# Epsilon as a third triple of the LayerNorm statistics in a fused two-layer transformer kernel

## The edit

The tile of statistics has nine entries per norm and not six. The third triple holds count 0, mean 0 and a sum of squares of 512 epsilon, set by two memsets behind the first two input norms, for all norms but those of in0. `bn_aggr` reads all three triples, so what it gives as variance is variance plus epsilon, and the 19 additions are gone; GpSimd takes its operand from the result of `bn_aggr`. Two kinds of norm have an epsilon that depends on data: for the mix norms the former `eps_mix` is written, times 512, into the third triples, and for att the former `eps_total`. Attention's centring (L1077) now waits for `bn_aggr` by a semaphore of its own.

```diff
-        stats = sb("stats", [P, len(NORMS), 6])
+        stats = sb("stats", [P, len(NORMS), 9])
...
             def root(*norm):
                 e = NORM[norm]
-                pool.wait_ge(var_ready, roots(e))
-                G.tensor_tensor(rstd[:, e:e + 1], var_eps[:, e:e + 1], minus_half[:], ALU.pow).then_inc(rstd_ready, 1)
+                pool.wait_ge(aggr_done, e + 1)
+                G.tensor_tensor(rstd[:, e:e + 1], mv[:, e, 1:2], minus_half[:], ALU.pow).then_inc(rstd_ready, 1)
...
-            def norm(name, t, src, meanwhile=lambda: None, eps=EPS):
+            def norm(name, t, src, meanwhile=lambda: None):
                 e = NORM[name, t]
-                V.bn_stats(stats[:, e], src).then_inc(stats_done, 1)
+                V.bn_stats(stats[:, e, 0:6], src).then_inc(stats_done, 1)
                 meanwhile()
                 dve.wait_ge(stats_done, e + 1)
-                V.bn_aggr(mv[:, e], stats[:, e]).then_inc(aggr_done, 1)
-                if name == "in0":
-                    return
-                dve.wait_ge(aggr_done, e + 1)
-                V.tensor_scalar(var_eps[:, e:e + 1], mv[:, e, 1:2], eps, None, ALU.add).then_inc(var_ready, 1)
+                V.bn_aggr(mv[:, e], stats[:, e, 0:6 if name == "in0" else 9]).then_inc(aggr_done, 1)
...
+            V.memset(stats[:, TT:, 6:8], 0.0).then_inc(no_count_set, 1)
+            V.memset(stats[:, TT:, 8:9], D * EPS).then_inc(eps_set, 1)
...
-            V.tensor_scalar(eps_mix[:], mv[:, e:e + TT, 1], EPS, EPS, ALU.add, ALU.mult).then_inc(eps_mix_ready, 1)
+            dve.wait_ge(no_count_set, 1)
+            dve.wait_ge(eps_set, 1)
+            V.tensor_scalar(stats[:, TT:3 * TT, 8].rearrange("p (h n) -> p h n", h=2)[:, :, 0:2],
+                            mv[:, e:e + TT, 1].rearrange("p (h t) -> p h t", h=2), EPS, D * EPS,
+                            ALU.add, ALU.mult).then_inc(eps_mix_ready, 1)
...
-            V.tensor_scalar(eps_total[:], row_total[:], row_total[:], EPS,
+            e = NORM["att", 0]
+            V.tensor_scalar(stats[:, e, 8:9], row_total[:], row_total[:], D * EPS,
                             ALU.mult, ALU.mult).then_inc(eps_scaled, 1)
...
-            norm("att", 0, acc[:, 1], eps=eps_total[:])
-            e = NORM["att", 0]
+            norm("att", 0, acc[:, 1])
+            dve.wait_ge(aggr_done, e + 1)
             V.tensor_scalar(y[:, 1], acc[:, 1], mv[:, e, 0:1], None, ALU.subtract).then_inc(att_centred, 1)
```

More of the change, by code:

```diff
@@ L186, in build_two_layers @@
         bo_hi, bo_lo = g_hi[:, 0], g_lo[:, 0]
-        stats = sb("stats", [P, len(NORMS), 6])
+        stats = sb("stats", [P, len(NORMS), 9])
         mv = sb("mv", [P, len(NORMS), 2])
-        var_eps = sb("var_eps", [P, len(NORMS)])
         rstd = sb("rstd", [P, len(NORMS)])
@@ L196, in build_two_layers @@
         row_total = sb("row_total", [P, 1])
-        eps_mix = sb("eps_mix", [P, TT])
-        eps_total = sb("eps_total", [P, 1])
         diag_hi, diag_lo = qT_hi, qT_lo
@@ L225, in build_two_layers @@
         d_loaded = [sem(f"d_loaded{r}") for r in range(NR)]
-        zeros_set, half_set, ident_bf_ready = sems("zeros_set half_set ident_bf_ready")
-        stats_done, aggr_done, var_ready, rstd_ready, neg_mr_ready, x_shifted = sems(
-            "stats_done aggr_done var_ready rstd_ready neg_mr_ready x_shifted")
+        zeros_set, half_set, ident_bf_ready, no_count_set, eps_set = sems(
+            "zeros_set half_set ident_bf_ready no_count_set eps_set")
+        stats_done, aggr_done, rstd_ready, neg_mr_ready, x_shifted = sems(
+            "stats_done aggr_done rstd_ready neg_mr_ready x_shifted")
         in_shift_ready, neg_mean_ready, mean_own_ready, att_centred, silu1_scale_ready = sems(
@@ L830, in result_norm @@
                     dve.wait_ge(eps_mix_ready, 1)
-                norm(name, t, acc[:, t], meanwhile, eps_mix[:, t:t + 1] if name == "mix" else EPS)
+                norm(name, t, acc[:, t], meanwhile)
             def result_norms(name, first, half):
```

## The program it belongs to

```python
def _layernorm(x, axis=-1, eps=1e-05):
    m = jnp.mean(x, axis=axis, keepdims=True)
    v = jnp.var(x, axis=axis, keepdims=True)
    return (x - m) / jnp.sqrt(v + eps)

x = x + _layernorm(_L0_attn_ref(_layernorm(x), weight, mask))          # block-masked 512 x 512 product
x = x + _layernorm(_L0_ffn_ref(_layernorm(x), gate, up, down, biases)) # SwiGLU, inner width 1376
x = x + _layernorm(_L1_attn_ref(_layernorm(x), Wqkv, bqkv, Wo, bo))    # one head of 128
x = x + _layernorm(_L1_ffn_ref(_layernorm(x), gate, up, down))         # quantised SwiGLU, output truncated to int8
```

## Where the time went without the edit

| | before |
|---|---|
| time, median of 3 runs (lowest, highest) | 177.36 us (176.87, 177.81) |
| the profiled execution: its own time | 176.71 us |
| its span, slowest core (all cores) | 174.7 us (173.1 to 174.7) |
| busy, share of the span: TensorE matmuls | 160.3 us, 92% |
| VectorE | 127.8 us, 73% |
| ScalarE | 88.8 us, 51% |
| GpSimd | 63.2 us, 36% |
| chain that ended last: TensorE, issue, DMA, VectorE | 68%, 15%, 5%, 4% |

### One profiled run, no edit

One profiled execution on the slowest core, in us unless ns is written; L12 is line 12 of the kernel. 1 busy time (PEld: TensorE's weight loads), 2 busy tenths in 40 slices (PEclk: granted clock), 3 DMA queues, 4 the chain that ended last, 5 costly groups with the idle time before them and its releaser, 6 DMA issues.

```text
span 174.7 us, 2918 instructions; the slowest of 8 cores (173.1 to 174.7 us)
## 1 busy us (share of the span) xinstructions
PE 160.3 (92%) x1029; PEld 140.1 (80%) x1029; DVE 127.8 (73%) x255; ACT 88.8 (51%) x157; POOL 63.2 (36%) x67
## 2 busy tenths in 40 slices
PE   7757999999999999999999999999999999999820
PEld 7646776999999888888888999999799878798820
DVE  0497498885977637297895757388798798999783
ACT  3604367546655652448364335424478875542511
POOL 2019059771344748165280345521230731000001
PEclk9995899999999999999999999999999999999985
DMA  5996886324075403999979444350000001000001
GB/s 142 187 320 209 244 284 187 83 113 120 2 251 181 173 0 15 349 251 299 289 275 293 108 127 165 122 184 0 2 0 0 6 0 44 20 0 0 0 0 60
DMA packets 9518, 22.28 MB, mean 128 GB/s; under 512 B 1568, under 2 KB 1952, under 8 KB 9504
## 3 DMA queue, kind: packets, MB, share of 16 engines
q1 hardware_dynamic: 9360, 22.04, 41.8%
q10 hardware_dynamic: 144, 0.07, 0.1%
HBM read 21.84 MB, written 0.26 MB: 127 GB/s over the span
## 4 chain that ended last, share of the span: by engine, by line
PE 68%; issue 15%; DMA 5%; DVE 4%; ACT 2%; SPq 1%; POOL 1%; POOLq 0%; DVEq 0%
PE ring L1194 13%; PE ring L1191 13%; PE ring L1190 13%; PE acc L1182 6%; PE acc L1183 6%; PE acc L1184 5%; DMA raw_gu<-w_mix_dram 5%; PE acc L1229 3%; PE acc L1201 2%; PE acc L1246 2%; PE acc L1236 1%; DVE stats L779 1%; SPq L403 1%; ACT y L603 1%; PE acc L1194 1%
## 5 line engine op out<-in xcount | busy, mean ns | idle before, releaser
L446 POOL TENSOR_TENSOR wgu_lo<-raw_gu,wgu_hi 128x512 fp32r<-128x512 f32 x18 | 29.1, 1619 | 35.5 <-ACT wgu_hi L552 35.4
L1191 PE MATMUL ring<-xT_hi,wgu_lo 128*128 128x256 f32 (+1 forms) x120 | 35.6, 318 | 0.0
L1190 PE MATMUL ring<-xT_hi,wgu_hi 128*128 128x256 f32 (+1 forms) x120 | 35.6, 318 | 0.0
L440 POOL TENSOR_TENSOR rstd<-var_eps,minus_half 128x1 f32<-128x1 f32 x19 | 10.8, 571 | 51.4 <-DVE var_eps L786 51.3
L1190 PEld LDWEIGHTS ring<-xT_hi,wgu_hi 128*128 128x128 f32 x120 | 22.8, 190 | 2.1 <-ACT xT_hi L546 0.2
L1191 PEld LDWEIGHTS ring<-xT_hi,wgu_lo 128*128 128x128 f32 x120 | 22.8, 190 | 1.9
L581 ACT CAST g_hi<-y 128x256 fp32r<-128x256 f32 (+2 forms) x17 | 8.0, 470 | 30.9 <-DVE y L933 30.9
L1194 PE MATMUL ring<-xT_lo,wgu_hi 128*128 128x256 f32 (+1 forms) x120 | 23.5, 318 | 0.0
L849 DVE TENSOR_TENSOR wgu_lo<-raw_gu,wgu_hi 128x512 fp32r<-128x512 f32 x17 | 17.1, 1007 | 7.8 <-ACT wgu_hi L552 7.8
L552 ACT CAST wgu_hi<-raw_gu 128x1024 fp32r<-128x1024 f32 x20 | 20.8, 1047 | 2.5 <-DMA raw_gu<-ffn_gu_dram 2.5
L869 DVE TENSOR_TENSOR wd_lo<-raw_d,wd_hi 128x512 fp32r<-128x512 f32 x16 | 20.7, 1300 | 0.0
(11 more groups left out here) (215 smaller groups left out, 350.9 us busy)
## 6 DMA issues: line engine op xcount, KB each, us to landing
raw_gu<-ffn_gu_dram SPq DMA_DIRECT2D x22, 512.0 KB, 4.7
raw_d<-ffn_d_dram SPq DMA_DIRECT2D x22, 256.0 KB, 5.1
x<-x_in_dram SPq DMA_DIRECT2D x4, 256.0 KB, 6.2
raw_gu<-mask_dram SPq DMA_DIRECT2D x4, 256.0 KB, 7.4
raw_gu<-w_mix_dram SPq DMA_DIRECT2D x4, 256.0 KB, 8.8
raw_gu<-w_qkv_dram SPq DMA_DIRECT2D x1, 768.0 KB, 5.4
bo<-b_o_dram SPq DMA_DIRECT2D x1, 256.0 KB, 2.9
raw_gu<-w_o_dram SPq DMA_DIRECT2D x1, 256.0 KB, 5.8
```

The source lines that it names most:

```text
L440: G.tensor_tensor(rstd[:, e:e + 1], var_eps[:, e:e + 1], minus_half[:], ALU.pow).then_inc(rstd_ready, 1)
L446: G.tensor_tensor(lo[:, 0].rearrange("p k m -> p (k m)"), raw_gu[:, r, 0:KC * P], f32(hi[:, 0].rearrange("p k m -> p (k m)")), ALU.subtrac ...
L1190: nc.tensor.matmul(dst, w[0], m[0], start=start and q == 0, stop=False)
L1191: nc.tensor.matmul(dst, w[late], m[1 - late], start=False, stop=False)
```

## Forecast, written ahead of the run

The prediction took TensorE, 92% busy, as the bound nearly everywhere around the change. Gains of 0.1, 0.13 and 0.06 us summed to about 0.3 us, giving 177.0 us, between 176.3 and 177.7.

## Timing with the edit

Change in run time: -0.59%.

| | before | after |
|---|---|---|
| time, median of 20 runs each (lowest, highest) | 177.62 us (175.75, 193.98) | 176.1 us (175.03, 177.62) |
| ratio after to before, 95% interval | | 0.9941 (0.9919 to 0.9963) |
| spans of the eight cores, profiled execution | 173.1 to 174.7 us | 171.9 to 175.8 us |

What follows compares the result with a forecast made beforehand.

Steps and rivals of the forecast that it cites:

- the list of places: Where TensorE or the program's end waits for a norm: two waits between 120 and 145 us, 0.3 us each, and the end.
- the first norms (mix, in1): First transpose's input ready before TensorE's idle matmuls end, next tile hanging on ScalarE's copies: an earlier norm gains nothing.
- the shift of in2's second tile: First of TensorE's two norm waits between 120 and 145 us: the shift stands behind one addition, worth about 0.1 us.
- attention's centring: Second norm wait of TensorE between 120 and 145 us: centring, and all behind it, comes about 0.13 us earlier.
- in3's scale: Before the last feed-forward part: the scale comes 0.2 us earlier, but TensorE runs ahead on four banks, so nothing gained.
- at the end 0.06 us are left: Final norm: root starts 0.23 us earlier, but ScalarE's centring ends at 171.45, last operation started at 171.55; about 0.06 us gained.
- `bn_aggr` gets up to 0.01 us longer: Cost on VectorE: each statistics aggregation over nine entries takes up to 0.01 us longer.
- the memsets cost nothing: Two memsets on VectorE run while it waits for loads, so they cost nothing.

## Afterwards

### Why the direction was right and the size was not

The change takes 19 additions of one column each from VectorE, and from ahead of each root on GpSimd, by letting `bn_aggr` give variance plus epsilon. Forecast were 0.3 us less, 177.0 us for 177.36, with a chance of 0.70 for a change within 0.5%. Measured was 0.59% less (0.4% to 0.8%), or 1.05 us, which is 176.3 us for 177.36, at the lower edge of the forecast range of 176.3 to 177.7. Of the 1.05 us, 0.85 are seen on all eight cores in the stretch from the first result norm to the last operation of VectorE. **The main cause: the additions stood on chains that TensorE waits for at more places than the forecast counted, two of which the profile lists under no wait and one under a wait 19 us later. With the additions kept on VectorE in a tile that nobody reads, the stretch took 149.13 us, between 149.59 before and 148.75 after: earlier roots give 0.46 us, and VectorE's own time 0.38 us on top of them.**

The norms are named by what they normalise: mix and ffn0 the results of the first two parts, in1 and in2 the inputs of the second and third part (four tiles each), att attention's result, in3 the input of the last feed-forward part, ffn1 the final result. A root is the power -1/2 that GpSimd takes of variance plus epsilon; a shift is the mean times the root, negated, which ScalarE needs for y, the normalised input that TensorE transposes.

- The forecast said that TensorE is the bound at 92% busy, and that an addition counts only where TensorE or the end waits for a norm. The rule held. What failed was the list of places.
- It said that in the first norms (mix, in1) the input is ready before TensorE's idle matmuls end, that the next tile hangs on ScalarE's copies, and that TensorE works without a wait from 32 to 122 us: nothing. This step failed. With the additions back for mix and in1 alone 0.23 us were lost. The transposes of in1's tiles 2 and 3 took 1.25 us before and 1.04 after; ScalarE's y for the second of these tiles ended 0.53 us after they had begun, and its first transpose started 0.05 us behind that end. The profile lists no wait there: the ends of matmuls are modelled, and the modelled end of the transpose before (40.13 us) lies behind the start of the next (40.12 us). In1's first transposes are the same case: the last idle matmul started at 25.85 us and ended by the profile at 26.07, the transposes started at 26.03, and what they followed was y, which ended at 25.98; after the change they followed it by as much and came 0.08 us earlier.
- It said that the shift of in2's second tile is worth 0.1 us. This term was mis-sized. The additions of ffn0 and in2 together cost 0.27 us when put back alone. At the shift itself the gain was 0.20 us; there ScalarE's copy ahead of y now ends at 122.02 us, as late as the shift (122.01). A further 0.06 us lie behind, up to attention's norm. Between the starts of the addition and of the shift lie 0.07 us, but the addition also waited for `bn_aggr` to end: from the start of `bn_aggr` to the start of the shift it was 0.29 us before and 0.11 after.
- It said that attention's centring comes 0.13 us earlier, and all behind it with it. The size was near, 0.17 us, but the path was not the whole one. Before, the residual followed the root (over at 141.07 us) and not the centring: with the additions kept on VectorE and the root alone earlier, 0.05 us were gained, and the rest came when the centring moved too.
- It said that in3's scale comes 0.2 us earlier, but that TensorE runs ahead on four banks: nothing. This step failed, and it was the largest miss of a single addition. With the addition back for in3 alone, the last feed-forward part took 25.33 us and not 25.14. TensorE is ahead there, but VectorE is behind and works without a break from the scale made of that root to the last quantised group, and TensorE waits for that group. VectorE, busy for 17.54 of 18.80 us there before with no wait in between, beside one wait of 0.5 us of TensorE for it, was the sign.
- It said that at the end 0.06 us are left. It was nothing: 1.77 us from the last `bn_stats` to the last operation before, 1.78 after, and 1.77 with the additions of att and ffn1 put back. Where the root is long over, as after, the last operation starts 0.10 us behind ScalarE's centring; where the root is clearly last, with the additions on GpSimd, it starts 0.04 us behind the root. Before, the centring had ended 0.10 us and the root 0.04 us ahead of it, so the centring was already a limit though the root ended later. The forecast compared the ends alone.
- It said that `bn_aggr` gets up to 0.01 us longer and that the memsets cost nothing. This was about right: 195 against 182 ns, and memsets at 0.8 us of the timeline.

So the sum of 0.1, 0.13 and 0.06 us had one term near its size, one of half its size and one that was nothing, and the two places put at nothing, mix with in1 and in3, held 0.41 us. That the direction was right needed only that some place gains.

On the price of an instruction of one column the Trainium skill (VectorE: DVE Perf Modes, "Rules for kernel authors") advises to minimise the number of operations and not of semaphores. In "The DRAIN you can't avoid" the same page reports of eight tensor copies that a semaphore behind each cost nothing extra. The first half agrees with these traces: an addition of 0.15 us held a chain up by up to 0.2 us. On the second they differ: an instruction that did not wait for the result of `bn_aggr` started 0.11 us after it had, and one that waited 0.22 us after, so that a wait for the result just made cost 0.11 us here, and the measurement decides.

The whole is 0.85 us in the stretch against 1.05 us in the ratio of the times. The difference is 0.1% and within the interval; nothing in the traces accounts for it.

### What to carry to other kernels

A tiny instruction between a statistic and its use can cost more than its own time, for it also waits for the result ahead of it: at in2's shift 0.11 us were that wait and 0.07 us the distance to the next start, and 0.15 us of work held the chains up by 0.17 to 0.2 us. Look for such chains not only in the list of waits but behind an engine that works without a break up to the last thing that TensorE waits for, and where an input ends just before, or in the middle of, the matmuls that read it. Where a constant can ride in the data that an instruction reads anyway it is nearly free (13 ns a norm), whereas moving the addition to GpSimd, which also makes the root, cost 1.18 us.

### What the runs showed of the hardware that was not expected

- `bn_aggr` takes a triple with count 0: with a sum of squares of 512 epsilon in it, it gives variance plus epsilon, for 195 ns over nine entries against 182 over six.
- A VectorE instruction that does not wait for the result of `bn_aggr` ahead of it starts 0.11 us after it (0.10 over six entries); with a wait for its result it starts 0.22 us after it (0.23 over nine). The profile shows the overlapping durations as busy time in both, so that the difference is seen in the starts alone. The Trainium skill (Perfetto Trace Analysis, "Optimizing Scalar/DVE Operations") says that the write-acknowledgement half of an instruction overlaps with the next one, and by the starts the trace agrees where nothing is waited for: the next one starts 0.11 us into a `bn_aggr` of 0.20 us.
- How long an operation of VectorE follows its input depends on the place: the residual of attention's part started 0.13 us behind a root on GpSimd, the last operation 0.04 us, and the latter 0.10 us behind ScalarE's centring. Why they differ is open.
- An addition of one column took 0.15 us on VectorE and 0.22 us on GpSimd, and with its epsilon in a tile 0.21 and 0.29 us.
- The loads at the start move a core by up to 4 us from execution to execution, but from the first result norm on the eight cores agreed within 0.03 us over 149 us, though their mean granted clocks over the span went from 0.966 to 0.992. On core 0, which has 0.966, the granted clock was 0.66 of full speed from 10 to 20 us, ahead of the stretch, and 0.99 from 30 to 170 us.
